# Attention over 512 rows: four output blocks in one group, and inverse sums turned in half arrays

**Profiler page.** One profiled execution on the slowest core, in us unless ns is written; L12 is line 12 of the kernel. 1 busy time (PEld: TensorE's weight loads), 2 busy tenths in 40 slices (PEclk: granted clock), 3 DMA queues, 4 the chain that ended last, 5 costly groups with the idle time before them and its releaser, 6 DMA issues.

```text
span 245.8 us, 4498 instructions; the slowest of 8 cores (244.1 to 245.8 us)
## 1 busy us (share of the span) xinstructions
PE 224.0 (91%) x1674; PEld 146.4 (60%) x1674; DVE 189.1 (77%) x319; ACT 148.6 (60%) x334; POOL 110.9 (45%) x120
## 2 busy tenths in 40 slices
PE   7779999799999999999999877969999999997795
PEld 7457654546455464746567654757576675655585
DVE  2687775948676766868648799889979899589993
ACT  2758665666668494868571894966558485623420
POOL 6350661240601010101011759794987959776542
PEclk9889999999999999999999999997999999999999
DMA  6940022030110000000000000011031200253101
GB/s 162 327 166 0 3 89 85 1 88 0 54 34 3 0 0 4 1 3 0 3 0 4 0 0 0 3 44 43 0 107 24 85 0 4 37 183 96 30 0 43
DMA packets 5652, 10.61 MB, mean 43 GB/s; under 512 B 888, under 2 KB 1400, under 8 KB 5632
## 3 DMA queue, kind: packets, MB, share of 16 engines
q1 hardware_dynamic: 5632, 10.34, 14.3%
HBM read 9.27 MB, written 0.28 MB: 39 GB/s over the span
## 4 chain that ended last, share of the span: by engine, by line
PE 53%; DVE 25%; issue 9%; ACT 5%; DMA 5%; POOL 1%; SPq 0%; DVEq 0%; ACTq 0%; POOLq 0%
PE PS L408 9%; PE PS L973 7%; DVE NMAX L667 5%; PE PS L62 5%; PE PS L63 5%; PE PS L64 5%; PE PS L383 5%; PE PS L367 4%; PE PS L987 3%; DVE PT L673 3%; DVE HL L68 3%; DMA WRAW<-w_qkv 3%; DMA GT<-gate_scratch 2%; PE PS L394 2%; DVE QP L1216 2%
## 5 line engine op out<-in xcount | busy, mean ns | idle before, releaser
L564 ACT ACTIVATE PR<-PS,NMAX 128x512 f32<-128x512 f32 x64 | 43.4, 684 | 32.7 <-DVE NMAX L667 32.7
L334 POOL TENSOR_SCALAR RB<-RINV 128x512 f32<-128x512 f32 x8 | 4.9, 617 | 77.3 <-DVE RINV L681 77.3
L667 DVE TENSOR_REDUCE NMAX<-PS 128x2 f32<-128x1024 f32 x32 | 38.9, 1218 | 0.6 <-PE PS L367 0.2
L68 DVE TENSOR_TENSOR HL<-HB,HH 128x512 fp32r<-128x512 f32 x32 | 32.5, 1019 | 6.9 <-POOL HH L1406 6.6
L1151 ACT ACTIVATE HB<-PS,CONST 128x512 f32<-128x512 f32 x32 | 22.0, 692 | 19.3 <-PE PS L64 17.0
L1137 ACT ACTIVATE A<-PS 128x512 f32<-128x512 f32 (+3 forms) x64 | 24.6, 439 | 14.5 <-PE PS L973 14.5
L673 DVE COPY PT<-PS 128x512 f32<-128x512 f32 x32 | 21.9, 684 | 14.9 <-PE PS L383 14.9
L383 PEld LDWEIGHTS PS<-ident,PR 64*128 64x128 f32 x512 | 18.6, 139 | 20.8 <-issue 19.5
L367 PE MATMUL PS<-QK 64*128 64x512 f32 x192 | 30.2, 418 | 0.0
L408 PE MATMUL PS<-PT,V 128*64 128x512 f32 x112 | 29.8, 615 | 0.3 <-DVE X L756 0.3
L1433 POOL TENSOR_TENSOR A<-A,causal 128x512 f32<-128x512 f32 x16 | 25.0, 1564 | 7.8 <-ACT A L1137 7.8
(11 more groups left out here) (224 smaller groups left out, 482.9 us busy)
## 6 DMA issues: line engine op xcount, KB each, us to landing
W1R<-w SPq DMA_DIRECT2D x8, 256.0 KB, 2.7
W2R<-w SPq DMA_DIRECT2D x8, 256.0 KB, 3.0
GT<-gate_scratch SPq DMA_DIRECT2D x8, 256.0 KB, 4.0
WRAW<-w_qkv SPq DMA_DIRECT2D x3, 512.0 KB, 6.5
QP<-QT SPq DMA_DIRECT2D x12, 64.0 KB, 2.0
WO<-w_o SPq DMA_DIRECT2D x1, 512.0 KB, 8.8
X<-x SPq DMA_DIRECT2D x1, 256.0 KB, 3.4
RAW<-w_qk SPq DMA_DIRECT2D x1, 256.0 KB, 9.2
```

What stands on the lines that cost most here:

```text
L68: return nc.vector.tensor_tensor(lo, src, hi.bitcast(F32), ALU.subtract)
L564: last = nc.scalar.activation(PR[:, c % 2, s, :], PS[:, 2 * (c % 2) + s, :], ACT.Exp, bias=NMAX[:, c % 2, s:s + 1], accum_out=RSUM[:, c // ...
L667: nc.vector.tensor_reduce(NMAX[:, c % 2, :], PS[:, b:b + 2, :], AX.X, ALU.max, negate=True).then_inc(max_ready, 1)
```

**Starting point.**

- time, median of 3 runs: 249.62 us (248.57 to 257.53)
- profiled execution: time 247.62 us, span 245.8 us
- granted TensorE clock of the cores: 0.979 to 0.993
- busy, share of the span: PE, DVE, ACT, POOL: 91%, 77%, 60%, 45%

**Task.**

```python
q = jnp.einsum('bsm,hmd->bhsd', x, kernel[0])
k = jnp.einsum('bsm,hmd->bhsd', x, kernel[1])
v = jnp.einsum('bsm,hmd->bhsd', x, kernel[2])
scale = jnp.float32(1.0 / (d * d * h))
scores = jnp.einsum('bhsd,bhtd->bhst', q, k) * scale
attn = jax.nn.softmax(scores, axis=-1)
out = jnp.einsum('bhst,bhtd->bhsd', attn, v)
out = jnp.transpose(out, (0, 2, 3, 1)).reshape(b, s, d * h)
out = jnp.einsum('bsf,fm->bsm', out, WO[0])
...
x = x + _L0_attn_ref(xn, ...) + _L0_ffn_ref(xn, ...)
```

**Patch.** The four calls of `outputs` of an iteration, which stood between turns, scores and projections, now stand one behind the other between the fourth scores and the third turn. `inverse_sums` makes eight transposes of 64 rows instead of four of 128, into the first 256 columns of banks 4 and 5 (banks 1 and 3 for the last pair) instead of all of bank 4 (bank 1), so it waits for both engines' copies of the turn before; ScalarE's copy reads the two banks.

```diff
-        def inverse_bank(n):
-
-            return 4 if n + 1 < PAIRS else 1
+        def inverse_banks(n):
+
+            return slice(4, 6) if n + 1 < PAIRS else slice(1, 4, 2)
...
                 pe.wait_ge(rb_ready, n + 1)
                 if n + 1 < PAIRS:
                     pe.wait_ge(ta_copied, TILES * (n + 1))
+                    pe.wait_ge(tb_copied, TILES * (n + 1))
                 else:
-                    pe.wait_ge(exp_ready, UNITS - 1)
+                    pe.wait_ge(exp_ready, UNITS)
+                banks = PS[:, inverse_banks(n), 0:TILES * DH]
                 for t in range(TILES):
-                    last = nc.tensor.transpose(PS[:, inverse_bank(n), cols(t)], RB[:, t, :, :].rearrange("p s d -> p (s d)"), ident[:])
+                    for r, rows in enumerate(HALVES):
+                        last = nc.tensor.transpose(banks[:, r, t * DH:(t + 1) * DH], RB[rows, t, :, :].rearrange("p s d -> p (s d)"),
+                                                   ident[rows, rows])
                 last.then_inc(r_ready, 1)
...
-                outputs(n - 1, 0)
                 turn(c)
                 scores(n, 2)
-                outputs(n - 1, 1)
                 if n + 2 < PAIRS:
                     pe.wait_ge(q_split, n + 3)
                     project((WKH, WKL), n + 2, 7, k_ready)
-                outputs(n - 1, 2)
                 turn(c + 1)
                 scores(n, 3)
-                outputs(n - 1, 3)
+                for t in range(TILES):
+                    outputs(n - 1, t)
                 turn(c + 2)
...
-                nc.scalar.activation(RT[:], PS[:, inverse_bank(n), :], ACT.Copy).then_inc(r_copied, 1)
+                nc.scalar.activation(RT[:].rearrange("p (t r q) -> p r t q", r=2, q=DH),
+                                     PS[:, inverse_banks(n), 0:TILES * DH].rearrange("p r (t q) -> p r t q", q=DH),
+                                     ACT.Copy).then_inc(r_copied, 1)
```

**After the run.** New time over old: 1.0402, so slower.

The changed kernel takes 258.66 us (257.6 to 260.64) against 249.64 us of the kernel before (median of 4 runs): ratio 1.0402, 95% interval 1.0317 to 1.0488. The medians differ by 9.0 us (3.6%); the ratio is taken from the fast runs alone, without those in which one die ran slower than the other, and is somewhat larger.

What follows compares the result with a forecast made beforehand. TensorE was taken to bound the middle pairs; 4.8 + 2.5 + 1.3 - 0.15 = 8.4 us slower gave 258.0 us, 8 times in 10 between 253.5 and 261.5; slower by over 2%: 0.82.

Steps and rivals of the forecast that it cites:

- Fewer layout switches: Output blocks of a pair on TensorE: four in a row take about 3.74 instead of 4.04 us, 0.3 us less.
- Half turns save 0.15 us: Inverse turns on TensorE: turning in half-array layout saves perhaps another 0.15 us per pair.
- The wait for the second copy: Inverse turns also write bank 5, so they wait for ScalarE's copy, ending at 62.75: they begin 0.57 us later.
- The lost filler: Without the first output block, TensorE stands about 1.2 us before the K projection, as the Q split ends near 66.4.
- The sum of a middle pair: Turn behind the group starts 1.3 us later, VectorE gives back about 0.35: net +0.95 us per pair.
- The first pair: Counted as one of five pairs at +0.95 us each, 4.8 us together.
- Pairs 6 and 7: Weight-centring pair about +2.5 us, waiting for VectorE's weight splits; last pair, without projections to fill with, +1.3 us.
- The other side: Engines keep TensorE fed through missed slack; only 0.45 us for each of seven pairs comes off, 246.5 us; within 2%: 0.15.

**Why the prediction was right, and where its steps missed.**

The prediction was 258.0 us, between 253.5 and 261.5; measured were 258.66 us.

**The main cause.** The kernel became slower because TensorE now waits for other engines. Layer 0 is a pipeline over pairs of heads, and in a middle pair (pairs 2 to 5, 13.50 us from one reciprocal of the row sums to the next) TensorE was idle only 0.46 us; after the change it is idle 1.83 us. The change put in two waits: 0.90 us ahead of the inverse turns (the transposes of the inverse row sums), for a second copy, and 0.93 us ahead of the K projection, which the output blocks used to fill. Each alone makes the kernel slower. With the output blocks grouped but the inverse sums turned as before, the ratio was 1.0238; with the half turns but the output blocks spread as before, 1.0231; with both, 1.0402. The two overlap: alone they lengthen a middle pair by 0.39 and 0.74 us, together by 0.92 and not by 1.13. With the second half of the inverse turns moved to a free bank (no wait for ScalarE's copy) and two output blocks put back ahead of the K projection, the ratio was 0.9965. On the slowest core 2.65 of the 10.2 us by which layer 0 grew come on top, a stretch at half clock in each of the last two pairs (below).

**Fewer layout switches.** The prediction gave the group of four output blocks 3.74 us instead of four times 1.01. It took 73.96 - 70.38 = 3.58 us, 0.46 less than the four singles, where 0.3 was forecast: the prediction doubled the time of two blocks in a row, which counts two of the three joins, at 0.15 us each. The Trainium skill, "TensorEngine Tiling (Array Packing)", section "Tiling Modes", says: "Changing tiling mode (not just tile) drains the TensorE". The trace agrees in direction, with 0.15 us for each of the three joins; no run separates the drain from other costs of a switch. A single block in the chain of the kernel before, and three rows of its timeline that the next steps use:

```profile
63.51 1.01 PE PS L408 x4
```

```profile
61.36 0.68 DVE L673 COPY PT<-PS 128x512 f32<-128x512 f32 x1
...
62.57 0.48 PE L62 MATMUL PS<-XH,WQL 128*128 128x512 f32 x1
...
71.18 0.71 PE L383 MATMUL PS<-ident,PR 64*128 64x64 f32 x16
```

**Half turns save 0.15 us.** This step failed. Before, the projection's first matmul began 0.38 us behind the first inverse turn (62.19 to 62.57); after, 0.39 us (64.38 to 64.77). The switch to the full-array layout of the projection is still there, one instruction later. Where the half turns ran without their new wait, a middle pair was 0.06 us shorter than with whole turns (13.83 against 13.89 us).

**The wait for the second copy.** The prediction had the inverse turns begin 0.57 us later, when ScalarE's copy ends. With the half turns alone they began 2.20 us behind the pair's reciprocal instead of 1.50, so 0.70 later: in both kernels they begin 0.15 us behind the end of the copy that frees them (62.04 to 62.19 before, 64.23 to 64.38 after), which the prediction left out. TensorE idled 0.87 us there instead of 0.16, and a middle pair grew by 0.74 us. A semaphore on one more bank tied TensorE to ScalarE's copy, which runs behind a pair of exponentials.

```profile
65.47 0.46 PE L397 MATMUL PS<-ident,RB 64*128 64x64 f32 x8 [0.87 <-ACT PT L576]
```

**The lost filler.** The prediction had TensorE stand about 1.2 us ahead of the K projection, for the split of Q. It stood 0.93 us. The chain is: exponentials, copy and split of Q on ScalarE and VectorE, then the K projection. An output block used to run meanwhile; behind the fourth scores it fills nothing, because there TensorE had work anyway. The wait is shorter than forecast because the inverse turns began later and saved nothing, so the third scores began 0.27 us earlier than before and not 0.6; the split of Q ended 0.55 us later and not 0.4.

**The sum of a middle pair.** Forecast +0.95 us, measured 14.42 - 13.50 = +0.92. That it came so near is in part luck, as two misses cancel. The K projection began 0.27 us earlier behind the reciprocal than before, not 0.4, and the group saved 0.46 us, not 0.3. Two output blocks that used to be done by then (2.02 us) were still to come, so the turn behind the group began 2.02 - 0.27 - 0.46 = 1.29 us later (forecast 1.3; 11.78 us behind the reciprocal instead of 10.49). VectorE gave back the other 0.37 us (forecast 0.35).

**The first pair.** The prediction counted it like the others, +0.95; it grew only by 0.32 us, from 14.10 to 14.42. The term was mis-sized because it measured from a middle pair: before the change this pair was already 0.60 us longer. TensorE waited in it 0.3 us ahead of the first output block, for the feed-forward values, and 0.7 us ahead of the output projection, and neither is left in the changed kernel (where it waits 1.37 us ahead of the inverse turns of this pair instead of 0.90).

```profile
PE PS L425 <- issue: 0.7, 1, 0.7
...
PE PS L408 <- DVE X L756: 0.3, 1, 0.3
```

**Pairs 6 and 7, and what the prediction did not see.** These two pairs have no Q and K projections; pair 6 has the centring of the second layer's weights in their place. The prediction gave +2.5 us to pair 6, +1.3 to pair 7 and -0.15 to the end of the layer. On a core of the changed kernel that kept its full clock, pair 6 took 14.75 - 12.36 = +2.39 us, by the wait that the prediction named: VectorE ran the weight splits from 110.91 and the copy behind them from 111.80, and TensorE stood 1.98 us, until 112.58. Pair 7 took +0.93 and the end, from its reciprocal to the next norm, +0.23. Their sum, +1.16, is the forecast sum, but neither term was right. With the half turns alone the end was 0.14 us shorter, as forecast, and with the grouping alone 0.36 longer.

The slowest core had +3.90 in pair 6, and +2.29 in pair 7 and the end. The difference, 1.51 + 1.14 = 2.65 us, is TensorE at half clock: behind an idle stretch of 1.97 us the granted clock was 0.52 in the next 2.5 us, six score matmuls took 1.66 us instead of 0.97, and the same instructions 6.49 us instead of 4.98 on the core that kept its clock. In pair 7 the clock fell behind waits of 0.90 and 0.78 us; from 127 to 130 us it was 0.56 on the slowest core and 1.00 on the other, which had the same two waits:

```profile
123.91 0.46 PE L397 MATMUL PS<-ident,RB 64*128 64x64 f32 x8 [0.90 <-ACT PT L574]
125.14 0.71 PE L383 MATMUL PS<-ident,PR 64*128 64x64 f32 x16 [0.78 <-ACT RT L581]
```

```profile
127.00:130.00 3.00, 3.00 (x26) 1.99 (x28) 2.28 (x3) 1.87 (x5) 0.00 (x0) 0.56 0.03 5
```

```profile
127.00:130.00 3.00, 3.00 (x16) 0.92 (x14) 1.19 (x1) 2.68 (x9) 0.00 (x0) 1.00 0.00 0
```

The fall to 1.2 GHz is no step of the prediction. That the sum came out near is partly luck. In the two profiled executions the slowest cores differ by 10.2 us in this layer, against 8.4 forecast: 2.65 us were left out, and 0.6 us of the first pair and 0.2 us of the others were too much. The medians of the times differ by 9.0 us; the profiled execution before, with 247.62 us, lay below its median. With two output blocks put back in the idle stretch, pair 6 ran at full clock and took 13.04 us.

**The other side** (the engines keep TensorE fed and only the savings count, 246.5 us) did not happen. Near it came only a variant: with both waits taken away a middle pair takes 13.09 us, and the time is 248.16 us.

**What to carry to other kernels.**

On an engine that is nearly full, the place of an instruction is worth as much as its cost: look at which wait each piece of work covers before grouping it to save switches. Here 0.46 us of saved switching was paid for with 0.93 us of waiting ahead of the K projection. When an output is spread over one more buffer, it takes on the waits of that buffer too; read from the trace who frees it last. Before giving a layout change a price, count the switches that it removes: here it moved one switch an instruction on, and the next matmul came no sooner (0.39 us behind the first turn instead of 0.38).

**What the runs showed of the hardware.**

All eight cores ran the same changed program, and five of them took 16.1 to 16.4 us for pair 6, three 14.7 to 14.8. On the two compared, the idle stretch of TensorE in it was the same within 0.01 us (1.97 and 1.98); one went to half clock and the other did not. So in this kernel the same stretch without TensorE work cost 1.5 us more behind it, or nothing. What decides it from core to core stays open. The three cores that ran at half clock in pair 7 too (12.67 to 12.74 us instead of 11.6) were the three with the longest spans, 255.8 to 256.3 us.

The clock also fell behind shorter waits. With two output blocks put back ahead of the K projection, pair 6 had no such stretch and took 13.02 to 13.04 us on all eight cores; but in pair 7, behind waits of 0.88 and 0.78 us, the turns took 1.12 us instead of 0.71, and all eight cores took 12.83 to 12.93 us:

```profile
120.18 0.46 PE L397 MATMUL PS<-ident,RB 64*128 64x64 f32 x8 [0.88 <-ACT PT L576]
121.42 1.12 PE L383 MATMUL PS<-ident,PR 64*128 64x64 f32 x16 [0.78 <-ACT RT L583]
```

The Trainium skill, "TensorE: Matmul & The Clock Gate", Part 1, says that "the default state is throttled, and activity releases the throttle", with levels of 1.2 and 2.4 GHz. The trace agrees: over these stretches the clock was 1.00 or near 0.5, and in the pairs shown it fell only behind a wait of TensorE.
